# The work ahead of the first pair as a sequence of its own per engine, with the FFN weights in three idle buffers

## The edit

The steps -5 to -1 are taken out. In their place each engine has its own list, `first()`. The synchronisation engine loads the first text pair ahead of the weights, and each halo copy of 127 partitions becomes one of 112 and one of 15. VectorE does the image arithmetic of batch 0, which GpSimd shared before, and the attention weights and the tokens are placed between its passes. GpSimd does that of batch 1. The three FFN weights have a buffer each, in parts of `h1`, `w_in` and `res`, and are loaded without waiting for one another's turn; all steps that quantise them now stand in the steps J = 0 to 2, at their ends apart from the first scaling. Their transposes use the PSUM tile `gu` in place of `turn`. In the steps from J = 0 on, the code of the other work is moved into helpers without change, other than the count of image copies (80 in place of 48 for each batch).

```diff
-        wprod = stage[:, 3]
-        wbuf = w_in[:, :].rearrange("p a k n -> p (a k n)")
+        wprod = (stage[:, 3], stage[:, 0])
         wr = stage[:, :].rearrange("p a n -> p (a n)").bitcast(BF16).rearrange("p (a n) -> p a n", a=2)
-        wscale = sb("wscale", [P, 4, WGRP * D // BLK])
+        wbuf = [h1[:, :].rearrange("p b t d -> p (b t d)")[:, 4 * D:], w_in[:, :].rearrange("p a k n -> p (a k n)"),
+                res[:, :].rearrange("p q t d -> p (q t d)")]
+        wscale = [v[:, :].rearrange("p t n -> p (t n)")[:, 0:4 * WGRP * D // BLK].rearrange("p (a n) -> p a n", a=4)
+                  for v in (gated, ffn_v, gated)]
...
+        w_flips = (energy[:, 0, :], energy[:, 1, :], gu[:, 1, :])
...
-        WEIGHT_STEPS = {-5: ("attention", 0), -3: ("scale", 0), -2: ("turn", 0), -1: ("scale", 1), 0: ("turn", 1),
-                        1: ("scale", 2), 2: ("turn", 2)}
-        ROUND_IN = {-2: 0, 0: 1, 2: 2}
-        def run(eng, slot, weight, around=None):
-            for J in range(FIRST, LOOP0):
+        WEIGHT_STEPS = {0: (("round", 0), ("scale", 1)), 1: (("turn", 0), ("round", 1), ("scale", 2)),
+                        2: (("turn", 1), ("round", 2), ("turn", 2))}
+        def run(eng, first, slot, weight, around=None):
+            first()
+            for J in range(0, LOOP0):
                 slot(J, J // PAIRS, J % PAIRS, J // PAIRS % 2)
-                if J in WEIGHT_STEPS:
-                    weight(*WEIGHT_STEPS[J])
+                for what, n in WEIGHT_STEPS.get(J, ()):
+                    weight(what, n)
...
-                sp.dma_start(img[1:P, :, 0, :], xr[0:P - 1, :, 1, :]).then_inc(img_loaded, 16)
-                sp.dma_start(img[0:P - 1, :, 3, :], xr[1:P, :, 0, :]).then_inc(img_loaded, 16)
-            for n, w in enumerate((Wq, Wk, Wv, Wo)):
-                sp.dma_start(w_in[:, n], w.rearrange("(k p) n -> p k n", p=P)).then_inc(attn_w_loaded, 16)
-            sp.wait_ge(zeros_ready, 2)
-            load_image(0)
+                for lo_, hi_ in ((0, P - 16), (P - 16, P - 1)):
+                    sp.dma_start(img[lo_ + 1:hi_ + 1, :, 0, :], xr[lo_:hi_, :, 1, :]).then_inc(img_loaded, 16)
+                    sp.dma_start(img[lo_:hi_, :, 3, :], xr[lo_ + 1:hi_ + 1, :, 0, :]).then_inc(img_loaded, 16)
+            def load_text(bt, tp, part):
+                sp.dma_start(h[:, tp, 2 + 2 * part:4 + 2 * part, :],
+                             txt[bt].rearrange("(p r) d -> p r d", p=P)[:, 2 * part:2 * part + 2, :])\
+                    .then_inc(text_loaded[part], 16)
             def load_ffn_weight(n):
                 w = (w_gate, w_up, w_down)[n]
                 parts, cols = WEIGHTS[n]
-                if n:
-                    sp.wait_ge(w_turned, TURN_A + n * KT)
-                sp.dma_start(wbuf[0:parts, 0:cols].rearrange("p (g k) -> p g k", k=w.shape[1]),
-                             w.rearrange("(g p) k -> p g k", p=parts)).then_inc(ffn_w_loaded, 16)
+                sp.dma_start(wbuf[n][0:parts, 0:cols].rearrange("p (g k) -> p g k", k=w.shape[1]),
+                             w.rearrange("(g p) k -> p g k", p=parts)).then_inc(ffn_w_loaded[n], 16)
+            def first():
+                load_text(0, 0, 0)
+                for n, w in enumerate((Wq, Wk, Wv, Wo)):
+                    sp.dma_start(w_in[:, n], w.rearrange("(k p) n -> p k n", p=P)).then_inc(attn_w_loaded, 16)
+                sp.wait_ge(zeros_ready, 2)
+                load_image(0)
+                load_text(0, 0, 1)
+                load_ffn_weight(0)
+                sp.wait_ge(w_product, 2)
+                load_ffn_weight(1)
+                sp.wait_ge(vdiff_ready, 1)
+                sp.wait_ge(vsum_ready, 1)
+                sp.wait_ge(smooth_ready, 1)
+                load_image(1)
+                load_ffn_weight(2)
+                load_text(1, 1, 0)
...
+            def first():
+                inverse_deviation(0)
+                inverse_deviation(1)
+                image_sum(1)
+                inverse_deviation(2)
+                image_difference()
+                column_differences(1)
+                inverse_deviation(3)
+                row_differences(1)
...
+                if isinstance(J, int) and J == 0:
+                    weight("scale", 0)
...
+            def first():
+                xn_copy(0, 0, PREP[0])
+                for n in range(TURN_A):
+                    act.wait_ge(w_turned, n + 1)
+                    nc.scalar.copy(wT[:, n].rearrange("p k n -> p (k n)"), w_flips[n]).then_inc(w_hi, 1)
+                for n in range(2):
+                    act.wait_ge(w_product, n + 1)
+                    if n:
+                        act.wait_ge(w_product, 2)
+                    nc.scalar.copy(wprod[n], rows[:, n, :]).then_inc(w_copied, 1)
+                gradient_sizes(0)
+                xn_copy(1, 0, PREP[1])
+                for g in range(2):
+                    square(0, g)
+                y_copy(0, 0, PREP[0])
+                vo_copy(0, 0, PREP[0])
+                root(0)
+                y_copy(1, 0, PREP[1])
+                vo_copy(1, 0, PREP[1])
+                xn_copy(2, 0, PREP[2])
+                y_copy(2, 0, PREP[2])
+                vo_copy(2, 0, PREP[2])
...
                 if what == "scale":
-                    turn_free(at[0])
+                    if n:
+                        pe.wait_ge(w_scaled, n)
+                        pe.wait_ge(w_lo, 2 + (n - 1) * KT)
                     spread(2 + n, parts)
                 if what == "turn":
-                    turn_free(at[0])
                     pe.wait_ge(w_quantised, n + 1)
+                    if n < 2:
+                        pe.wait_ge(w_scaled, n + 2)
                     for k in range(KT):
-                        if k:
-                            pe.wait_ge(w_lo, 2 + n * KT + k)
+                        pe.wait_ge(w_lo, 2 + n * KT + k)
                         if n < 2:
                             for g in range(WGRP):
-                                last = flip(wbuf[0:parts, g * D + k * P:g * D + (k + 1) * P],
-                                            turn[:, g // 4, (g % 4) * WROWS:(g % 4 + 1) * WROWS], g % 4 == 0)
+                                last = flip(wbuf[n][0:parts, g * D + k * P:g * D + (k + 1) * P],
+                                            gu[:, g // 4, (g % 4) * WROWS:(g % 4 + 1) * WROWS], g % 4 == 0)
                         else:
-                            last = flip_row(wbuf[:, k * INNER:(k + 1) * INNER], CHUNKS)
+                            for c, s in enumerate(CHUNKS):
+                                last = flip(wbuf[n][:, k * INNER + s:k * INNER + s + P],
+                                            gu_flat[:, c * P:(c + 1) * P], c % 4 == 0)
                         last.then_inc(w_turned, 1)
...
+            def first():
+                pe.wait_ge(consts_ready, 2)
+                turn_tokens(0)
+                pe.wait_ge(attn_w_loaded, 64)
+                for n in range(TURN_A):
+                    for m in range(KT):
+                        for k in range(KT):
+                            last = flip(w_in[:, n, k, m * P:(m + 1) * P],
+                                        w_flips[n][:, (m * KT + k) * P:(m * KT + k + 1) * P], m + k == 0)
+                    last.then_inc(w_turned, 1)
+                pe.wait_ge(w_hi, TURN_A)
+                for n, (lhs, rhs) in enumerate(((wT[:, 0], wT[:, 1]), (wT[:, 2], w_in[:, 3]))):
+                    for k in range(KT):
+                        for m in range(KT):
+                            last = mm(rows[:, n, k * D:(k + 1) * D], lhs[:, m, k * P:(k + 1) * P],
+                                      rhs[:, m, :], m == 0, m == KT - 1)
+                    last.then_inc(w_product, 1)
+                spread(0, P)
+                spread(1, P)
+                turn_tokens(1)
+                pe.wait_ge(w_copied, 2)
+                pe.wait_ge(w_lo, 2)
+                for Jn in range(PAIRS):
+                    if Jn == 2:
+                        turn_tokens(2)
+                    pe.wait_ge(xn_lo, Jn + 1)
+                    if Jn:
+                        pe.wait_ge(y_lo, Jn)
+                    y_of(Jn, 0, PREP[Jn])
+                    if Jn:
+                        pe.wait_ge(vo_lo, Jn)
+                    vo_of(Jn, 0, PREP[Jn])
...
+                if isinstance(J, int) and J == 0:
+                    weight("scale", 0)
...
                 if what == "scale":
-                    dve.wait_ge(ffn_w_loaded, 16 * (n + 1))
+                    dve.wait_ge(ffn_w_loaded[n], 16)
+                    if n == 2:
+                        dve.wait_ge(w_quantised, 1)
                     mark = block_max(w, s[:, 0])
                     settle(mark)
                     tick(nc.vector.tensor_reduce(wmax[0:parts, 0:1], s[:, 0], AX.X, ALU.max))
                     nc.vector.reciprocal(s[:, 3], s[:, 2]).then_inc(w_scaled, 1)
                 if what == "round":
                     dve.wait_ge(w_arg, n + 1)
```

(203 more changed lines are left out.)

188 lines of the change are left out of this document (94 added, 94 removed).

## What the kernel has to compute

```python
h = _L0_tok_ref(x)                    # sum over channels of hypot(Sobel x, Sobel y): 256 tokens
h = jnp.concatenate([h, txt], axis=1) # 768 tokens of 256
h = h + _L0_attn_ref(_layernorm(h, axis=-1), Wq, Wk, Wv, Wo)
h = h + _L0_ffn_ref(_layernorm(h, axis=-1), w_gate, w_up, w_down)

def _L0_attn_ref(x, Wq, Wk, Wv, Wo):
    q = x @ Wq; k = x @ Wk; v = x @ Wv
    attn = softmax(einsum('bid,bjd->bij', q, k) * 4)
    return (attn @ v) @ Wo

def fp4_linear(x, w):                 # fp4: blocks of 16, scale = max|x| / 6, values on a grid of 8
    return einsum('bsk,nk->bsn', fp4_quant_dequant(x), fp4_quant_dequant(w))

def _L0_ffn_ref(x, w_gate, w_up, w_down):   # w_gate, w_up: 704 x 256, w_down: 256 x 704
    h = silu(fp4_linear(x, w_gate)) * fp4_linear(x, w_up)
    return fp4_linear(h, w_down)
```

## The kernel as it stood

| what | value |
|---|---|
| time, median of 3 (lowest to highest) | 1860.52 us (1860.51 to 1865.21) |
| span of the profiled execution | 1867.3 us |
| VectorE (DVE) busy | 1631.2 us, 87% |
| TensorE (PE) busy | 1416.8 us, 76% |
| GpSimd (POOL) busy | 885.5 us, 47% |
| ScalarE (ACT) busy | 847.1 us, 45% |
| start of the first pair's energies | 136.4 us |

### Profiler output for the unedited kernel

One profiled execution on the slowest core, in us unless ns is written; L12 is line 12 of the kernel. 1 busy time (PEld: TensorE's weight loads), 2 busy tenths in 40 slices (PEclk: granted clock), 3 DMA queues, 4 the chain that ended last, 5 costly groups with the idle time before them and its releaser, 6 DMA issues.

```text
span 1867.3 us, 30718 instructions
## 1 busy us (share of the span) xinstructions
PE 1416.8 (76%) x10450; PEld 1023.6 (55%) x10450; DVE 1631.2 (87%) x3871; ACT 847.1 (45%) x1095; POOL 885.5 (47%) x608
## 2 busy tenths in 40 slices
PE   1236577788778788878778787878778887889975
PEld 1114355556556566556556565556556655667653
DVE  0675779999999999999999999899999999998876
ACT  0214254545536364545536354545536454555421
POOL 1443534554545554454544555455554545454433
PEclk6557789989999999989989999989999899999998
DMA  2010010101001010101001010101001010000000
GB/s 83 34 51 25 6 38 14 38 20 37 21 19 46 12 43 21 37 22 36 22 19 46 12 42 22 37 21 36 24 18 47 12 40 24 12 12 13 6 12 17
DMA packets 33093, 51.35 MB, mean 28 GB/s; under 512 B 1670, under 2 KB 16294, under 8 KB 32934
## 3 DMA queue, kind: packets, MB, share of 16 engines
q1 hardware_dynamic: 32934, 49.26, 7.9%
HBM read 36.67 MB, written 12.58 MB: 26 GB/s over the span
## 4 chain that ended last, share of the span: by engine, by line
DVE 48%; issue 25%; PE 16%; ACT 4%; POOL 4%; DMA 2%; DVEq 1%; SPq 0%; POOLq 0%; ACTq 0%
DVE ffn_s_hi L1004 8%; PE gu L542 6%; PE energy L542 5%; DVE gated L979 4%; DVE ffn_s L828 4%; PE rows L542 4%; DVE prob L966 2%; DMA img<-in_x_dram 2%; DVE stats L1120 2%; DVE xn L1030 2%; DVE yT L865 2%; POOL rstd L386 2%; DVE stats L1069 1%; DVE ffn_r L856 1%; DVE ffn_r L843 1%
## 5 line engine op out<-in xcount | busy, mean ns | idle before, releaser
L542 PE MATMUL gu<-gT,xqT 128*128 128x352 f16 x1152 | 229.6, 341 | 218.7 <-DVE gated L979 218.1
L471 ACT ACTIVATE gated<-gu,w_size 128x352 f32<-128x352 f32 x192 | 106.3, 554 | 526.8 <-PE gu L542 522.7
L348 POOL TENSOR_TENSOR ffn_v<-ffn_r,ffn_s_hi 128x704 f16<-128x704 bf16 x96 | 131.9, 1374 | 363.2 <-DVE ffn_r L860 363.2
L542 PEld LDWEIGHTS gu<-gT,xqT 128*128 128x128 f16 x1152 | 110.3, 103 | 293.9 <-DVE gated L979 236.4
L542 PE MATMUL energy<-xnT,yT 128*128 128x512 f16 (+1 forms) x1152 | 233.1, 358 | 14.6 <-issue 7.3
L542 PE MATMUL gu<-uT,xqT 128*128 128x352 f16 x1152 | 241.8, 354 | 0.0
L542 PE MATMUL rows<-vo,probT 128*128 128x256 f16 x1728 | 217.5, 283 | 9.3 <-DVE vo L865 9.3
L542 PE MATMUL rows<-dT,hqT 128*128 128x256 f16 x1728 | 208.1, 276 | 17.1 <-DVE yT L865 12.3
L542 PEld LDWEIGHTS rows<-vo,probT 128*128 128x128 f16 x1728 | 176.4, 102 | 43.9 <-DVE vo L865 10.7
L542 PEld LDWEIGHTS rows<-dT,hqT 128*128 128x128 f16 x1728 | 168.8, 99 | 47.7 <-DVE yT L865 19.2
L458 ACT CAST probT<-turn 128x768 f16<-128x768 f32 x192 | 152.9, 796 | 81.9 <-PE turn L552 75.7
(11 more groups left out here) (138 smaller groups left out, 2996.5 us busy)
## 6 DMA issues: line engine op xcount, KB each, us to landing
img<-in_x_dram SPq DMA_DIRECT2D x16, 768.0 KB
out_dram<-res SPq DMA_DIRECT2D x48, 256.0 KB, 2.1
img<-in_x_dram SPq DMA_DIRECT2D x32, 381.0 KB
h<-in_txt_dram SPq DMA_DIRECT2D x32, 256.0 KB, 2.7
w_in<-in_L_ffn_w_gate_dram SPq DMA_DIRECT2D x1, 704.0 KB
w_in<-in_L_ffn_w_up_dram SPq DMA_DIRECT2D x1, 704.0 KB
w_in<-in_L_ffn_w_down_dram SPq DMA_DIRECT2D x1, 704.0 KB
w_in<-in_L_attn_Wq_dram SPq DMA_DIRECT2D x1, 256.0 KB, 2.8
```

Of the source, the lines that this page charges most:

```text
L348: return nc.gpsimd.tensor_tensor(o.rearrange("p (n k) -> p n k", k=BLK), a.rearrange("p (n k) -> p n k", k=BLK), s.unsqueeze(2).broadcast_ ...
L471: nc.scalar.activation(gated[:, t, a * HALF:(a + 1) * HALF], gu[:, 0, 0:HALF], ACT.Silu, scale=w_size[:, 2, 0:1]).then_inc(silu_ready, 1)
L542: return nc.tensor.matmul(o, l, r, start=first, stop=last)
```

## On the chip

The kernel now needs 2.6% less time.

| | before | after |
|---|---|---|
| time, median | 1861.11 us (1860.51 to 1865.21, 4 runs) | 1814.28 us (1813.06 to 1814.91, 4 runs) |
| ratio | | 0.9737, 95% interval 0.9723 to 0.9751 |
| span of the profiled execution | 1867.3 us | 1813.1 us |
| DVE busy, idle | 1631.2, 236.1 us | 1624.0, 189.1 us |
| first pair's energies start | 136.2 us | 67.4 us |

The change saves 46.8 us. The spans differ by 54.2 us; the execution profiled before was some 8 us longer than the median of its kernel (a measured time is 1.8 us more than its span), so the traces show where the time went, and the medians how much. Of the 54.2 us, 47.0 are DVE's idle time (236.1 less 189.1) and 7.2 its busy time. The starts of energies in the table are those of PE's first matmul; the chain of waits puts the first at 136.4 us.

A forecast was written before the change was run, and what follows sets the result against it. DVE was taken to bound the kernel in its long middle, which the change leaves untouched. Ahead of the first pair 70 us go, weight steps give back 25, net 45 us: 1816 us, range 1800 to 1833.

The forecast's parts named there:

- 70 ahead of the first pair: Ahead of the first pair: energies start at about 66 us instead of 136.4, so 70 us are removed.
- 25 given back by the weight steps: Pairs 0 to 2: gate's scaling, rounding and turning and up's scaling move in, run serially and cost 24 to 25 us.
- the second text pair, squares and channel sums: DVE's list ahead of the first pair: second token pair, squares, root and channel sums last to 52 us.
- a turn: Turning of the gate weight, moved into pairs 0 to 2: two rounds of 2.7 us, most of it waiting; 5.4 us.
- a GpSimd pass: Pairs 0 to 2: a GpSimd pass of 3.7 us, exposed once more ahead of the last turn; counted as 4 us.
- The way to the other side: Split halo copies stay at 24 GB/s, image passes start at 43 us, weight steps cost 60: about 1870 us; slower 0.02.

## Afterwards

### Why the prediction was right

The prediction was 1816 us (1800 to 1833) with 0.95 for faster; the kernel took 1814.28 us against 1861.11. The forecast saving was 45 us (70 ahead of the first pair, 25 given back by the weight steps), the measured one 46.8.

**The main cause: DVE no longer stands idle for the first image.** Two halo copies of 127 partitions (the rows above and below each partition's own) moved their 381 KB each at 23 to 24 GB/s, and DVE waited 44.5 us for GpSimd's pass over that image. With each copy cut into 112 and 15 partitions and nothing else changed, the image landed at 13.8 us instead of 43.4, the first energies came 29.6 us earlier, and the kernel took 1835.41 us: 26.4 of 47 us by medians, 30 by the ratio to the kernel before. The Trainium skill ("DMA: Bandwidth & Descriptors", "Why a DMA increments its semaphore by 16 and not by 1") says that a copy runs on the largest number of DMA engines, up to 16, that divides its slowest dimension, with 127 partitions as its example of one engine. The rates here agree: 23 to 24 GB/s with 127 partitions, and 265 GB/s in the second slice of 6.5 us after the split. So does the busy share of the 16 DMA engines in the kernel before, 0.07 from 14 to 30 us, about one engine of 16 (the last two numbers of the row are that share and GB/s):
```profile
14.00:30.00 16.00, 2.37 (x8) 1.61 (x7) 0.00 (x0) 0.58 (x1) 0.00 (x0) 0.64 0.07 24
```

**The second cause: the rest of the new work ahead of the first pair, above all the order of each engine's list.** The prediction said that DVE would prepare tokens and the attention weights while the image travels. With everything changed but the FFN weight steps, which were put back where they stood against the first pair, the kernel took 1817.89 us, 17.5 us less than with the split alone (20 us by ratios). DVE's first image pass was to start by 23 us and started at 19.5; the second text pair, squares and channel sums were to be done at 52 us and were at 50.4; the first energies were forecast at 66 us and came at 67.4. That VectorE rather than GpSimd does the sums and differences of the first image mattered little: with them back on GpSimd the kernel took 1816.77 us. That the order is the larger part of the 17.5 us is inferred from this; the separate weight buffers were not taken out by themselves.

**The two causes are not additive, which the prediction didn't say.** Undoing the split in the changed kernel costs 42.3 us (1856.53 against 1814.28), not 26 to 30. The new order wants image 1 ahead of the first pair as well. With only image 0 split the kernel took 1832.90 us, and DVE waited 17.4 us for a layer-norm deviation of 0.7 us that stood behind the sum of image 1 in GpSimd's list.

**Given back by the weight steps: 24 to 25 us forecast, 17.5 us measured** (the first three pairs in 120.7 instead of 103.1 us). This term was sized too high by 7 us. Over these pairs DVE's busy time grew by 13.9 us (69.5 to 83.4) and its idle time by 3.6 (33.6 to 37.2), where the forecast had some 7 us of waiting: most of the 5.4 us of a turn, and 4 for a GpSimd pass. Part of the difference is PE's clock. The first pair's two energy groups took 4.05 and 3.86 us at a granted clock of 0.50 and 0.54 (the lower level, 1.2 GHz, all or most of the time) in the kernel before, and 2.11 and 2.12 us at 1.00 (2.4 GHz) in the changed kernel. Stretches of both groups, before and after; the third number from the end is the clock:
```profile
136.17:140.20 4.03, 4.03 (x13) 1.66 (x12) 2.12 (x8) 0.00 (x0) 1.45 (x1) 0.50 0.07 23
141.34:145.20 3.86, 3.86 (x14) 1.90 (x15) 0.00 (x0) 1.01 (x2) 1.09 (x1) 0.54 0.07 24
```
```profile
67.36:69.47 2.11, 2.11 (x14) 1.07 (x11) 2.07 (x4) 1.87 (x2) 0.30 (x1) 1.00 0.15 28
71.53:73.65 2.12, 2.12 (x14) 1.36 (x15) 0.00 (x0) 1.00 (x2) 0.00 (x0) 1.00 0.00 0
```
DVE starts to read the second group 6.3 us after the first one starts, where it was 9.1 us before, so 2.7 us of this reach DVE. The rest isn't taken apart. That the steps are serial work which costs about the same in either place was right: moving gate's scaling and rounding back ahead gave 1819.43 us, all four steps 1817.89.

**How far the match is luck.** In the two profiled executions the terms are 68.8 us less and 17.5 back, 51.3 net and not 45; the executions differ by 54.2 us and the medians by 46.8. Single executions of one kernel spread by 6 us and more. So that the forecast lies within 1.7 us of the median is in part luck; what the traces bear out is that its two terms were right to 1 us (70 against 68.8) and 7 us (24 to 25 against 17.5).

**An error that cancelled:** the sum up to the first energies had no term for GpSimd beside DVE, which stood only among the ways to the other side. In the changed kernel the third pair's two token passes took 6.3 us and the second pair's 3.8, where a pair takes 0.73 with GpSimd idle. Timelines of DVE and GpSimd in the changed kernel:
```profile
5.98 0.73 DVE L1046 TENSOR_SCALAR xn<-h,mean,rstd 128x256 f32<-128x256 f32 x2 [0.83 <-POOL rstd L374]
...
36.08 3.81 DVE L1046 TENSOR_SCALAR xn<-h,mean,rstd 128x256 f32<-128x256 f32 x2 [0.81 <-POOL rstd L374]
...
52.84 6.32 DVE L1046 TENSOR_SCALAR xn<-h,mean,rstd 128x256 f32<-128x256 f32 x2 [0.82 <-POOL rstd L374]
```
```profile
36.01 3.41 POOL L390 TENSOR_TENSOR vsum<-img 128x1536 f32<-128x1536 f32 x1
...
52.77 3.42 POOL L394 TENSOR_TENSOR vdiff<-img 128x1536 f32<-128x1536 f32 x1
56.27 2.74 POOL L378 TENSOR_TENSOR hsum<-vdiff 128x1536 f32<-128x1536 f32 x1
```
Each of these image passes holds one token pass until it ends: 8.7 us in all (3.81 and 6.32 less 0.73 each). The first energies came 1.4 us later than forecast all the same, so the rest of the sum was some 7 us too long; 3.5 of that is the start of the first image pass, 19.5 and not 23 us. The trace of the kernel before had the hold too: there such a pair of passes, at 63.0 us, took 5.58 us beside GpSimd. The Trainium skill ("SBUF — State Buffer", "SBUF: two separate sides") tells of a port pair that GpSimd and some operations of VectorE hold for a whole instruction; these rows agree.

**The way to the other side** (halo copies still at 24 GB/s, weight steps costing 60 us) did not come about; with the slow copies and the new lists the kernel takes 1856.53 us, still 0.3% under the kernel before.

**Left open:** the split of the 17.5 us over its parts (text first in the load order, DVE's order, the order in which PE takes the pairs, the separate weight buffers), and whether separate weight buffers win anything with the old order; neither was tried. Single executions of one kernel differ by 6 to 12 us (1817.76 and 1823.94; 1858.65 and 1870.22), and no run shows where.

### What to carry to other kernels

Look at the transfer rate in narrow slices. Here a rate that stayed flat at some 24 GB/s was a copy over 127 partitions, and cutting it into 112 and 15 cured it. When an earlier arrival is handed on undiminished, the order around it was a plain chain; when a new order brings the next load onto the path too, price that load as well. A tiny operation that others wait for (here a deviation of 0.7 us) is better placed ahead of a pass in its engine's list that may wait for a transfer; that placement was not tried here.

### What the runs showed of the hardware that was not expected

- The synchronisation engine's own list stops too. In the changed kernel with unsplit copies, the issue of the second halo copy takes 17.2 us and that of the small text load behind it 16.6. Timeline of its queue:
```profile
4.13 17.20 SPq L285 DMA_DIRECT2D img<-in_x_dram  x1
21.37 16.58 SPq L288 DMA_DIRECT2D h<-in_txt_dram  x1
```
  With the split copies an issue at the same place in the list takes a median of 0.47 us. In the kernel before, the first text pair was issued only at 36.2 us for this reason; with the split alone it went out at 17.8.
- Copies at 24 GB/s in the loop, 32 us in each 100 or so, cost some 2 us of 1625 at most. With images 1 to 15 unsplit, an image issued at 632.0 us was first read by GpSimd at 676.2, 44 us later, and no engine waited for one there.
- PE's clock in the first pair depended on what stood ahead of it. In the four kernels with FFN weight steps right ahead (before, split alone, gate's scaling and rounding ahead, all four steps ahead) the first 12 matmuls of the energies took 4.05 us at a granted clock of 0.50; in the kernel before, PE had been busy for 0.5 us of the 10 us ahead. In the four others, with 24 projection matmuls right ahead (62.7 to 67.4 us in the changed kernel), they took 2.11 or 2.12 us at 1.00.
